# A two-layer graph kernel: set-up in another order, edge counts without closing zero matmuls, gathers six tiles ahead, three sums moved

## What was changed

Set-up: the first normalization starts with the first tile of `x`; the work on the edge lists, the small transposes and the transposes of `W` stand between its later tiles. GpSimd adds the bias to `X` tile by tile in the edge counts instead of in set-up. Edge counts: the two closing matmuls of zeros are dropped, and ScalarE waits for the tile of `xn @ W` instead of for the closed counts. Units: a unit's gather is issued six units ahead of the scatter beside it in GpSimd's order, instead of four; one wait for a late small transfer stands later; in the extra loop the next gather is issued ahead of the wait for the scatter, and the wait for the last one stands behind all units. Tail: three of the eight sums are done at the third unit from the end, between its second matmul and the next unit's first; the banks of the sums are numbered anew.

```diff
+AHEAD = U + 2
+SUM_BANK = (0, 1, 6 + len(SPLIT) % 2, 2, 3, 7 - len(SPLIT) % 2, 4 + NS % 2, 5 - NS % 2)
+SOONER = 3
 ...
 # gpsimd
             pool.wait_ge(*count("bias_in", 16 * 8))
-            bias(0, 1)
             pool.tensor_tensor(BC[:, 3, :], BC[:, 3, :], BC[:, 4, :], ALU.add).then_inc(S("biases_added"), 1)
             for m in range(T):
 
                 pool.wait_ge(*count("h_done0", m + 1))
                 pool.tensor_tensor(H[:, m, :], H[:, m, :], BC[:, 0, :], ALU.add).then_inc(S("h_biased"), 1)
+                pool.wait_ge(*count("xn_ready0", m + 1))
+                pool.tensor_tensor(X[:, m, :], X[:, m, :], BC[:, 1, :], ALU.add).then_inc(S("x_biased0"), 1)
 ...
             for at_ in range(U):
                 gather1(at_)
-            pool.wait_ge(*count("bias_in", 16 * 11))
 ...
                     pool.wait_ge(S("index_set"), i * 2 + 3)
-                    pool.wait_ge(S("more_y_out"), i * 16 + 16)
                     pool.sem_inc(S("pool_passed"))
                     pool.indirect_dma_start(more_g, None, toks[1], bass.IndirectOffsetOnAxis(ap=icur[:, 0:1], axis=0),
                                             bounds_check=N - 1, oob_is_err=False).then_inc(S("more_g_in"), 16)
-                pool.wait_ge(S("more_g_in"), more_units * 16 + 16)
-                pool.sem_inc(S("pool_passed"))
-
-            for at_ in range(U, NS + U):
+                    pool.wait_ge(S("more_y_out"), i * 16 + 16)
+                    pool.sem_inc(S("pool_passed"))
+                return more_units
+
+            for at_ in range(U, NS + AHEAD):
                 if at_ < NS:
                     gather1(at_)
-                scatter1(at_ - U)
-                if at_ % 3 == 2 and at_ // 3 - 1 < T:
-                    last_bias(at_ // 3 - 1)
+                if at_ >= AHEAD:
+                    scatter1(at_ - AHEAD)
+                if at_ % 3 == 2 and 2 <= at_ // 3 < T + 2:
+                    if at_ // 3 == 2:
+                        pool.wait_ge(*count("bias_in", 16 * 11))
+                    last_bias(at_ // 3 - 2)
 ...
-                if at_ == LOOP_AT + U:
-                    extra_units()
+                if at_ == LOOP_AT + AHEAD:
+                    more_units = extra_units()
+            pool.wait_ge(S("more_g_in"), more_units * 16 + 16)
+            pool.sem_inc(S("pool_passed"))
 ...
 # scalar: W's transposes are copied out between the tiles of the first norm, and
-                act.wait_ge(*count("ct_ready", m + 1))
+                act.wait_ge(*count("h_ready0", m + 1))
                 for h in range(2):
                     act.activation(CT[:, m, h * 512:(h + 1) * 512], PS[:, 2 * (m % 2) + h, :], ACT.Copy
                                    ).then_inc(S("ct_done"), 1)
-                act.wait_ge(*count("h_ready0", m + 1))
 ...
 # tensor, set-up
-            pe.wait_ge(*count("edge_f_ready", 2))
-            pe.wait_ge(*count("small_in", 32))
-            tr(0, 0, edge_f[:, 0, :])
 ...
             for m in range(T):
                 transposes(0, m)
+                if m == 3:
+                    pe.wait_ge(*count("edge_f_ready", 2))
+                    tr(4, 0, edge_f[:, 0, :])
+                    tr(4, P, edge_f[:, 1, :]).then_inc(S("small_ready"), 1)
+                if m >= K:
+                    k = m - K
+                    if k == 0:
+                        pe.wait_ge(*count("gnnw_in", 16))
+                    if k >= 2:
+                        pe.wait_ge(*count("small_done", k - 1))
+                    for j in range(K):
+                        ins = tr(4 + (k + 2) % 4, j * P, W[:, 0, j, k * P:(k + 1) * P])
+                    ins.then_inc(S("wT_ready"), 1)
+                if m == 5:
+                    pe.wait_ge(*count("small_in", 32))
 ...
 # tensor, edge counts
                         pe.matmul(banks[0], targets, onehot_s[:, slot, 0:512].rearrange("p a n -> p (a n)"),
-                                  start=False, stop=False)
+                                  start=False, stop=True, skip_group_check=True)
 ...
-                pe.matmul(banks[0], zero_b[:, 0:P], zero_b, start=False, stop=True)
-                pe.matmul(banks[1], zero_b[:, 0:P], zero_b, start=False, stop=True).then_inc(S("ct_ready"), 1)
-
+                if m == 0:
+                    pe.wait_ge(*count("wT_done", K))
 ...
 # tensor, units and tail
+            def sum_rest(m):
+                pe.matmul(PS[:, SUM_BANK[m], :], ident[:, :], H[:, m, :], start=True, stop=False)
+                pe.matmul(PS[:, SUM_BANK[m], :], SWT[:, m * P:(m + 1) * P], B2R1[:, :], start=False, stop=False)
+
             for at_ in range(NS):
                 if at_ + 2 < NS:
                     rows_T1(at_ + 2)
+                if at_ == NS - 3:
+                    rows_out1(at_)
+                    pe.wait_ge(*count("bias_in", 16 * 11))
+                    pe.wait_ge(*count("eT_done1", NS))
+                    pe.wait_ge(*count("eh_done1", PLACE[SPLIT[-2]] + 1))
+                    for m in range(SOONER):
+                        sum_rest(m)
                 if at_ + 1 < NS:
                     hidden1(at_ + 1)
-                rows_out1(at_)
+                if at_ != NS - 3:
+                    rows_out1(at_)
 ...
-            for m in range(T):
+            for m in range(SOONER, T):
 ...
 # vector: the same order at the third unit from the end, and
-            norm(0, input_tile)
+            norm(0, input_tile, edge_tables)
```

More of the change, by code:

```diff
@@ L625, in evict_xT, with norm @@
                                ).then_inc(S(f"xT_done{n}"), 1)
-            def norm(n, lag):
+            def norm(n, lag, behind=None):
                 for m in range(T + lag):
@@ L633, in norm, with evict_wT @@
                         evict_xT(n, m - lag)
+                        if behind:
+                            behind(m - lag)
             act.wait_ge(*count("consts", 8))
[L637 to L640, removed]
+            def evict_wT(m):
+                k = m - K
+                if k >= 0:
+                    act.wait_ge(*count("wT_ready", k + 1))
+                    act.activation(W[:, 3, k, :], PS[:, 4 + (k + 2) % 4, :], ACT.Copy).then_inc(S("wT_done"), 1)
+            norm(0, 1, evict_wT)
             act.wait_ge(*count("grow_ready", 1))
             def evict_block(m):
-                act.wait_ge(*count("ct_ready", m + 1))
+                act.wait_ge(*count("h_ready0", m + 1))
                 for h in range(2):
@@ L977, in _ @@
             pe.wait_ge(*count("consts", 8))
-            pe.wait_ge(*count("edge_f_ready", 2))
-            pe.wait_ge(*count("small_in", 32))
-            tr(0, 0, edge_f[:, 0, :])
[L982 to L993, removed]
             for m in range(T):
                 transposes(0, m)
+                if m == 3:
[3 more added lines that the diff above has]
+                if m >= K:
+                    k = m - K
+                    if k == 0:
[7 more added lines that the diff above has]
+                    pe.wait_ge(*count("small_in", 32))
+                    for j in range(HJ):
+                        tr(5, j * E0, rows_sm[0:E0, 0, j:HID:HJ])
+                        ins = tr(5, 32 + j * E1, rows_sm[0:E1, 1, j:HID:HJ])
+                    ins.then_inc(S("small_ready"), 1)
             pe.nop().then_inc(S("onehot_free"), 4)
@@ L1002, in _ @@
             pe.wait_ge(*count("grow_ready", 1))
-            pe.wait_ge(*count("wT_done", K))
             def degree_parts(k):
@@ L1019, in _ @@
                 for h in range(2):
-                    pe.matmul(banks[h], zero_b[:, 0:P], zero_b, start=True, stop=False)
+                    pe.matmul(banks[h], zero_b[:, 0:P], zero_b, start=True, stop=False, skip_group_check=True)
                 end = pe.value_load(grow_i[0:1, 1, m:m + 1], min_val=1, max_val=NG * (m + 1))
@@ L1463, in _ @@
                     extra_units()
-            pe.wait_ge(*count("bias_in", 16 * 11))
             pe.wait_ge(*count("eh_done1", NS))
             pe.wait_ge(*count("hid_done1", len(SPLIT)))
-            for m in range(T):
+            for m in range(SOONER, T):
                 if m == 6:
+                    pe.wait_ge(*count("ey_done1", NS - 1))
+                if m == 7:
                     pe.wait_ge(*count("ey_done1", NS))
-                pe.matmul(PS[:, (6 + m) % 8, :], ident[:, :], H[:, m, :], start=True, stop=False)
-                pe.matmul(PS[:, (6 + m) % 8, :], SWT[:, m * P:(m + 1) * P], B2R1[:, :], start=False, stop=False)
+                sum_rest(m)
             for m in range(T):
@@ L1477, in _ @@
                 for c in range(2):
-                    ins = pe.matmul(PS[:, (6 + m) % 8, :], diag_tw[:, m, c, :], YG[m][:, c, :], start=False, stop=(c == 1))
+                    ins = pe.matmul(PS[:, SUM_BANK[m], :], diag_tw[:, m, c, :], YG[m][:, c, :], start=False, stop=(c == 1))
                 ins.then_inc(S("combined"), 1)
@@ L1502, in inverse_root, with norm @@
                 settle()
-            def norm(n, before):
```

(38 more changed lines are left out.)

## What the kernel has to compute

```python
xn = layernorm(x)
x = x + gnn0(xn, edges) + mix0(xn)                  # gnn0: norm @ (xn @ W.T + b), norm from the 0/1 adjacency
x = x + ffn0(layernorm(x))                          # 16 experts of 64 tokens, and a shared one
xn = layernorm(x)
x = x + gnn1(xn, edges) + mix1(xn)                  # gnn1: sums over the edges, divided by their number
# ffn1: 64 experts, the two best for each token, on x1
probs = softmax(x1 @ Wg + bg); topk_vals, topk_idx = top_k(probs, 2)
sparse_w = sum(one_hot(topk_idx, 64) * topk_vals[..., None], axis=-2)
h = relu(einsum('bsd,edh->bseh', x1, W1) + b1)      # W1: 64 x 512 x 256, W2: 64 x 256 x 512
expert_out = einsum('bseh,ehd->bsed', h, W2) + b2
out = layernorm(einsum('bse,bsed->bsd', sparse_w, expert_out) + x1) * gamma + beta
x = x + out
```

## The kernel as it stood

| what | value |
|---|---|
| time, median of 3 runs | 898.82 us (897.6 to 905.77) |
| the profiled execution | 896.96 us, span 895.2 us |
| busy over the span: PE, DVE, ACT, POOL | 737.0, 420.4, 283.4, 174.6 us |
| the chain that ended last, by engine | PE 59%, DMA 17%, DVE 14%, issue 4%, ACT 2% |
| transfer of the edge lists done, first work on them | 10.42 us |
| first tile of `xn` written, last tile | 21.84 us, 32.50 us |
| the closing matmuls of zeros of one block | 65.49 and 65.71 us, next matmul 65.92 us |
| POOL adding to `X` in set-up (L502, first eight) | 24.40 to 35.49 us |
| the eight sums of input and bias at the tail (L1471, L1472) | 853.25 to 870.01 us |
| loads of the chosen rows at the tail (L464) issued | from 857.81 us, 8 of 512 KB, median 7.5 us to landing |

### Profiler output for the unedited kernel

One profiled execution on the slowest core, in us unless ns is written; L12 is line 12 of the kernel. 1 busy time (PEld: TensorE's weight loads), 2 busy tenths in 40 slices (PEclk: granted clock), 3 DMA queues, 4 the chain that ended last, 5 costly groups with the idle time before them and its releaser, 6 DMA issues.

```text
span 895.2 us, 12432 instructions
## 1 busy us (share of the span) xinstructions
PE 737.0 (82%) x3757; PEld 471.9 (53%) x3757; DVE 420.4 (47%) x895; ACT 283.4 (32%) x718; POOL 174.6 (19%) x169
## 2 busy tenths in 40 slices
PE   2599999899989769967799999997379988649695
PEld 1343443777965234563387788786245554325332
DVE  2867876712675921168255782434812111001028
ACT  2477876404523211202313533212023322103201
POOL 1500101000031433454100000000035445224100
PEclk9999999999998969957999999999579999869798
DMA  8500000000008449871010010005949999978552
GB/s 284 176 1 0 0 1 0 1 1 1 1 1 312 158 154 358 235 225 64 9 40 1 1 48 1 1 1 192 396 155 391 406 408 404 383 297 332 230 196 94
DMA packets 51156, 133.35 MB, mean 149 GB/s; under 512 B 9466, under 2 KB 10378, under 8 KB 51104
## 3 DMA queue, kind: packets, MB, share of 16 engines
q1 hardware_dynamic: 43984, 120.06, 35.4%
q0 software_dynamic: 7120, 12.61, 4.9%
HBM read 120.31 MB, written 20.97 MB: 158 GB/s over the span
## 4 chain that ended last, share of the span: by engine, by line
PE 59%; DMA 17%; DVE 14%; issue 4%; ACT 2%; SPq 1%; POOL 1%; DVEq 0%; ACTq 0%; POOLq 0%
PE PS L942 14%; DMA acc_scratch<-H,ic 5%; PE PS L974 5%; DMA XN<-tok_scratch,rows_i 4%; PE PS L909 4%; PE PS L1029 4%; PE PS L1031 4%; PE PS L1364 3%; PE PS L1042 3%; PE PS L1298 3%; PE PS L1353 2%; DMA W<-in_L_ffn_W_dram 2%; PE PS L1061 2%; PE PS L1063 2%; DMA later<-in_L_ffn_W_dram 2%
## 5 line engine op out<-in xcount | busy, mean ns | idle before, releaser
L909 PE MATMUL PS<-ident,XN 128*128 128x128 f32 x274 | 52.5, 322 | 47.9 <-DMA XN<-tok_scratch,rows_i 25.9
L909 PEld LDWEIGHTS PS<-ident,XN 128*128 128x128 f32 x274 | 39.7, 194 | 79.6 <-issue 39.8
L559 POOL DMA_INDIRECT XN<-tok_scratch,rows_i x31 | 32.1, 1037 | 237.6 <-DVE rows_i L1996 219.7
L1610 DVE TENSOR_SCALAR XN<-iota_h,edge_c 128x1024 f16 x156 | 65.6, 482 | 23.2 <-PE PS L1031 18.5
L1029 PE MATMUL PS<-XN,B 128*128 x156 | 60.8, 390 | 5.6 <-issue 2.7
L1031 PE MATMUL PS<-XN,B 128*128 x156 | 60.8, 390 | 0.0
L502 POOL TENSOR_TENSOR X<-X,BC 128x512 f32<-128x512 f32 x24 | 33.5, 1408 | 130.7 <-DVE XN L1513 123.5
L1812 DVE COPY B<-PS 128x512 f32<-128x512 f32 x31 | 21.4, 692 | 78.0 <-PE PS L1353 50.1
L619 ACT ACTIVATE sd<-mv,epsc 128x1 f32<-128x1 f32 x40 | 11.6, 292 | 130.8 <-DVE mv L1497 94.3
L567 POOL DMA_INDIRECT chosen_scratch<-B,rows_i x31 | 31.3, 1010 | 99.8 <-DVE B L1812 68.3
L1805 DVE COPY XN<-PS 128x256 f32<-128x256 f32 x19 | 8.1, 425 | 87.9 <-PE PS L1298 87.9
(11 more groups left out here) (383 smaller groups left out, 1648.8 us busy)
## 6 DMA issues: line engine op xcount, KB each, us to landing
later<-in_L_ffn_W_dram SPq DMA_DIRECT2D x48, 512.0 KB, 10.4
W<-in_L_ffn_W_dram SPq DMA_DIRECT2D x42, 512.0 KB, 13.2
CT<-in_L_ffn_W_dram SPq DMA_DIRECT2D x40, 512.0 KB, 14.0
later<-in_L_ffn_w_dram SPq DMA_DIRECT2D x20, 512.0 KB, 8.1
W<-in_L_ffn_w_dram SPq DMA_DIRECT2D x12, 512.0 KB, 10.1
CT<-chosen_scratch SPq DMA_DIRECT2D x8, 512.0 KB, 7.5
W<-in_L_mix_w_qkv_dram SPq DMA_DIRECT2D x3, 1024.0 KB, 11.9
X<-in_x_dram SPq DMA_DIRECT2D x4, 512.0 KB, 5.3
```

Source lines behind the costliest of these rows:

```text
L559: pool.indirect_dma_start(G1[u], None, toks[1], bass.IndirectOffsetOnAxis(ap=rows_i[:, 0, c:c + 1], axis=0), bounds_check=N - 1, oob_is_er ...
L909: return pe.transpose(PS[0:w, bank, c0:c0 + rows], in_, ident[0:rows, 0:rows])
L1610: ins = dve.tensor_scalar(onehot_s[:, ds((v & 1) * 4 + j, 1), :], iota_h[:, :], edge_c[:, 0, ds(group * 4 + j, 1)], None, ALU.is_equal)
```

## A guess before measuring

A different bound in each of four stages: serial set-up, TensorE in the counts, streaming weights in the units, a wait for the last weights at the tail. Gains of 12, 3, 9 and 5.5 us sum to 29.5: 869 us, range 859 to 880.

## Measured

Change in run time: -2.5%.

The changed kernel takes 878.79 us (median of 4, 877.68 to 881.02) against 898.21 us before (median of 4, 897.51 to 905.77): 19.4 us less, a ratio of 0.9749 (95% interval 0.9704 to 0.9794). The profiled execution has a span of 879.3 us against 895.2 us. Lines of the changed kernel have other numbers: its count matmuls are L1044 and L1046, its transposes L921, the units' matmuls L1312 and L1367 (experts that share a unit) and L1288 and L1294 (one expert), the sums L1469 and L1470, the combining matmuls L1504.

The account below looks back on a forecast made before the run.

Parts of the forecast that it names:

- Set-up: Before the edge counts, a serial chain: VectorE starts near 6.5 us, counts near 26 instead of 38.2; 12 us saved.
- Closing matmuls: In the edge counts, where TensorE is busy 111 of 117 us: sixteen matmuls at 0.21 us, counted as 3 us.
- Gathers and sums: Units: 9 of 26 us of gather waits won; tail: three sums, 6.3 us, move into a 7.6 us weight wait, 5.5 won.
- Early waits for gathers: In the units until 761 us: hidden behind weights streaming with full transfer engines; only the gap after 761 us can be won.
- The rate of about 405 GB/s: In the units: weights stream at 406 GB/s with the transfer engines full until 761 us, then the rate falls to 337.

## Afterwards

### Why the prediction was right in direction and 10 us too low

The time fell by 19.4 us; 29.5 us were forecast, to 869 us, and 878.8 us lies 1.2 us inside the upper end of the range, 859 to 880. That it lies inside is owed to the width of the range: in the two profiles set-up gave 12.6 us, the closing matmuls took 0.6, and the units with the sums gave 10.6, together 22.6 where 29.5 were counted. Point by point:

- **Set-up, forecast -12 us: right.** The main cause of the gain is the earlier start of the edge counts: their first matmul starts at 29.13 us instead of 41.75, and with the old set-up and GpSimd's additions put back alone the kernel took 891.4 us, 12.6 us more than the changed one. The steps of the forecast fit as well: VectorE now starts on the first tile at 5.03 us (6.5 forecast, 16.2 before), the eight tiles are done at 22.46 us (23), and the group tables take 1.8 us (2; 4.9 before). Five other traces with the new set-up have the first count matmul at 29.2 to 30.4 us, so the start itself varies by about 1 us. The tables shrank since GpSimd no longer adds beside them: before, the first three took 1.23, 1.18 and 1.18 us, until GpSimd's last addition ended at 36.71 us, and the next one took 0.16. The Trainium skill states in "SBUF — State Buffer", section "Who interferes with whom", that GpSimd and certain operations of VectorE exclude each other for a whole instruction; the two traces agree, with 1.23 us for the first table beside GpSimd's additions and 0.15 us without.
- **Closing matmuls, forecast -3 us: wrong in sum.** Inside the counts the changed kernel is 2.3 us shorter (no run put the other fourteen closing matmuls back, so that this is theirs is argued, from 0.21 us for each). But the prediction took the closers as work alone and passed over what they signalled: with them gone ScalarE copies the last block only after the `xn` by `W` matmuls of that block. In the seven earlier blocks ScalarE comes later anyway, and its copies there show no wait; at the last block everything waits for the copy, and from the last count matmul to the first matmul of the graph sum it took 12.67 us instead of 9.78. Closing the last block alone again brought that to 9.79 us and the median to 876.1 us. By the two profiles the part costs 0.6 us as made, in place of winning 3.
- **Gathers and sums, forecast -9 and -5.5 us: the mechanism was right, the sum was not.** From the first unit to the first combining matmul the stretch fell from 213.2 to 202.6 us, 10.6 us instead of 14.5. Early waits for gathers did turn into waits for weights, as forecast: those for gathers fell from 25.9 to 4.0 us, those for weights rose from 13.8 to 24.4, and up to the extra loop only 0.9 us were won. The step that failed is adding the two terms: the prediction let the three sums move into a wait that the earlier gathers had already shortened. That wait, for the last weights, was 7.6 us with the old order of the gathers; with the gathers ahead and the sums back at the tail TensorE starts on the last weights 177.6 us after the first unit instead of 184.2, and the wait is 3.75 us. With GpSimd's old order put back, so that only the sums were changed in it, the stretch took 204.5 us, 8.6 less than before; with the sums put back, so that only the gathers were, 205.6, 7.6 less; with both changed 202.6, 10.6 less. So beside the earlier gathers the sums are worth 3.0 us, and beside the sums the gathers 1.9. That the weights are the limit was shown by leaving out 44% of the weight bytes inside the units, part of the experts' second matrices, which took the stretch to 167.9 us; in that kernel the old order of the gathers costs 17.6 us instead of 1.9. The rate of about 405 GB/s that the prediction took for the weights is that of all transfers: of the 404 GB/s over 84 us of the changed kernel's units, the weights' queue carried 349. The Trainium skill gives 435 GB/s as the ceiling of the DMA ports and about 358 for one core's transfers to and from HBM ("DMA: Bandwidth & Descriptors", section "Where 436 GB/s comes from"); the measured 404 lies 7% below the first and above the second, and the measurement decides.
- **Not foreseen: TensorE's clock in layer 1's `xn @ wn`.** That stretch took 35.25 us before and 39.16 us in the changed kernel's profile, with a granted clock of 0.96 and 0.86 for the same matmuls. The same code shows such a spread from run to run: five traces, the changed kernel's and those of four kernels that differ from it only in the units or the tail, have the same instructions up to there and took 39.16, 38.24, 34.94, 38.05 and 38.69 us, and with the old set-up put back it was 38.04 us. With only one trace of the kernel before, it stays open whether the longer times are as frequent there. The Trainium skill states in "TensorE: Matmul & The Clock Gate", section "What's actually happening", that the number of slow matmuls at a kernel's start differs from run to run of one kernel; these traces show such a difference in the middle of one, 34.94 to 39.16 us. The stretch accounts for 3.9 us between the two profiles; how much of the difference between the medians it makes is open.

### What to carry to other kernels

Two gains that feed on the same wait aren't added: work out when the shared resource, here the stream of weights, lets the last unit start, and let the terms share the wait that is left. When an instruction that computes nothing is dropped, look for what its semaphore released, above all in the last round of a loop, where the consumer no longer comes late. The surest term was the plainest one: an engine that starts on the first arrived data at 5 us instead of 16, with nothing behind it to take the time back.

### What was not expected of the hardware

A wait of TensorE of several us costs more than its length here, since matmuls after it run at the lower clock. In the changed kernel the 32 first matmuls of a unit took 1.93 us without a wait and 3.64 us after one for weights, as in these two lines of its timeline, the second in a stretch where the granted clock was 0.50, which is 1.2 of 2.4 GHz:

```profile
781.54 1.93 PE L1312 MATMUL PS<-CT,XN 128*32 128x256 f32 x32
...
818.29 3.64 PE L1312 MATMUL PS<-CT,XN 128*32 128x256 f32 x32 [4.38 <-DMA CT<-in_L_ffn_W_dram]
```

So with 44% of the weight bytes inside the units left out, the stretch from the first unit to the first combining matmul lost 34.7 us where only 24.4 us of waits for weights had stood. The two windows of that stretch, the changed kernel's and then that run's (the length, the busy us of PE, PEld, DVE, ACT and POOL, the granted clock, the DMA share and GB/s), show the rest: the same 1130 matmuls kept TensorE busy for 161.95 us instead of 171.64, at a granted clock of 0.99 instead of 0.92, and 24.4 and 9.7 us make 34.1 of the 34.7.

```profile
650.96:853.57 202.61, 171.64 (x1130) 94.56 (x1131) 33.39 (x67) 49.90 (x172) 72.60 (x71) 0.92 0.83 325
652.70:820.60 167.90, 161.95 (x1130) 90.39 (x1130) 33.38 (x67) 49.77 (x172) 72.55 (x71) 0.99 0.73 251
```
